# Token dispatch and return by indirect DMA in place of one-hot matrices and matmuls, in a two-layer transformer with routed experts

**Profile.** How to read it: one execution, slowest core, us unless ns; L and a number is a source line. 1 busy time by engine, 2 the same in 40 slices (tenths; PEclk the granted TensorE clock), 3 DMA queues, 4 the chain that set the end, 5 groups by cost and what they waited for, 6 DMA issues and landing times. The chain is left out here.

```text
span 2344.8 us, 27059 instructions
## 1 busy us (share of the span) xinstructions
PE 1662.7 (71%) x8032; PEld 795.8 (34%) x8032; DVE 1778.5 (76%) x4025; ACT 1330.0 (57%) x2853; POOL 419.1 (18%) x402
## 2 busy tenths in 40 slices
PE   2573763787688767887678767887688867856858
PEld 1121121122452226322462226322462226323527
DVE  1534789698968979698968989698968988489662
ACT  1240883478635785368635785368735785368322
POOL 0001122111300232012310132012310131024000
PEclk8795885799789878999799888899799878966979
DMA  5414121220462023420453023520354003311303
GB/s 102 84 45 76 20 52 23 44 23 1 111 137 43 1 61 104 98 28 1 97 121 73 0 61 105 99 28 1 92 118 77 0 1 104 75 12 37 115 0 95
DMA packets 145925, 138.76 MB, mean 59 GB/s; under 512 B 13208, under 2 KB 129256, under 8 KB 145768
## 3 DMA queue, kind: packets, MB, share of 16 engines
q1 hardware_dynamic: 145774, 136.99, 27.1%
HBM read 115.39 MB, written 21.04 MB: 58 GB/s over the span
## 5 line engine op out<-in xcount | busy, mean ns | idle before, releaser
L692 POOL TENSOR_TENSOR ranks<-back_arena 128x512 f32<-128x512 f32 x256 | 303.8, 1193 | 854.5 <-ACT back_arena L1165 743.5
L1315 DVE TENSOR_REDUCE mx<-PS 128x1 f32<-128x512 f32 x512 | 336.0, 684 | 145.9 <-PE PS L772 142.2
L1136 ACT ACTIVATE back_arena<-PS,ntrial 128x512 bf16<-128x512 f32 x512 | 362.0, 712 | 26.1 <-issue 21.7
L1079 ACT ACTIVATE front_arena<-PS 128x512 f32<-128x512 f32 x512 | 293.0, 613 | 141.5 <-PE PS L784 140.4
L867 PE MATMUL PS<-back_arena 96*128 96x512 bf16 x512 | 217.6, 457 | 128.8 <-ACT back_arena L1136 125.9
L772 PE MATMUL PS<-front_arena 120*128 120x512 f16 x512 | 215.9, 431 | 102.5 <-DMA front_arena<-parts 83.3
L1176 ACT ACTIVATE back_arena<-PS 128x512 f32<-128x512 f32 x256 | 148.7, 596 | 234.4 <-PE PS L931 233.1
L1024 PE MATMUL PS<-xeT,w 128*128 128x128 f32 x1536 | 241.4, 314 | 51.6 <-ACT ye L1214 32.5
L1556 DVE SCALAR_TENSOR_TENSOR back_arena<-PS,back_arena 128x512 f32<-128x512 f32 x256 | 167.4, 687 | 123.5 <-ACT back_arena L1176 121.7
L784 PE MATMUL PS<-front_arena 121*128 121x512 f16 x512 | 198.3, 405 | 67.8 <-DVE mx L1315 30.7
L1024 PEld LDWEIGHTS PS<-xeT,w 128*128 128x128 f32 x1536 | 219.5, 221 | 77.8 <-issue 52.5
(11 more groups left out here) (236 smaller groups left out, 2569.2 us busy)
## 6 DMA issues: line engine op xcount, KB each, us to landing
w<-in_L_ffn_w_kernel SPq DMA_DIRECT2D x128, 344.0 KB, 3.7
front_arena<-parts SPq DMA_DIRECT2D x48, 512.0 KB
wo<-in_L_ffn_wo_kernel SPq DMA_DIRECT2D x64, 320.0 KB, 4.0
parts<-front_arena SPq DMA_DIRECT2D x24, 768.0 KB, 4.6
back_arena<-parts SPq DMA_DIRECT2D x96, 128.0 KB, 6.3
front_arena<-parts SPq DMA_DIRECT2D x48, 128.0 KB
xin<-in_L_attn_x SPq DMA_DIRECT2D x8, 256.0 KB, 15.7
out<-xres SPq DMA_DIRECT2D x8, 256.0 KB, 6.6
```

The lines of the kernel that those rows point to most:

```text
L692: pool.tensor_tensor(work[:, j % 4, :], ranked[:, j % 4, :], far[:, j % 4, :], ALU.subtract).then_inc(rank_masked.sem, rank_masked.one())
L1079: act.activation(probs0[:, w % RING, :], bank(to[0]), ACT.Exp, scale=SCALE0).then_inc(prob0.sem, prob0.one())
L1136: act.activation(junk[:, n % 2, :], bank(4 + at % 2), ACT.Sign, scale=(1.0, FAR)[r], bias=ntrial[:, r, i:i + 1], accum_out=signs[:, r, i:i ...
L1315: dve.tensor_reduce(mx0[:, g:g + 1], bank(to[0]), AX.X, ALU.max).then_inc(tile_maxed.sem, tile_maxed.one())
```

**Old kernel.**

- time, median of 3 runs: 2340.09 us (2336.43 to 2347.21)
- the profiled execution's own time: 2346.52 us
- its span: 2344.8 us
- busy: TensorE matmul / weight load: 1662.7 (71%) / 795.8 (34%)
- busy: VectorE (DVE): 1778.5 (76%)
- busy: ScalarE (ACT): 1330.0 (57%)
- busy: GpSimd (POOL): 419.1 (18%)
- TensorE clock granted, mean share of full speed: 0.842
- matmuls on `disp`, all (L993): 88.7 us, 128 of them
- transposes of `comb`, all (L988): 47.8 us, 256 of them
- ScalarE copies to `combT`, all (L1203): 38.8 us, 64 of them

**Computes.**

```python
x = x + _L0_attn_ref(_layernorm(x), ...)
x = x + _L0_ffn_ref(_layernorm(x), ...)
x = x + _L1_attn_ref(_layernorm(x), ...)
x = x + _L1_ffn_ref(_layernorm(x), ...)

def _L1_ffn_ref(inputs, router_w, w0_kernel, w1_kernel, wo_kernel):   # G = 8 groups (batches), S = 512, M = 128, E = 8
    x = inputs.reshape(G, S, Mm)
    logits = jnp.einsum('GSM,ME->GSE', x, router_w)
    C = 128                                             # slots of each expert
    # idx1, idx2: best and second expert of a token; gate1, gate2: their softmax values
    # p1, p2: the token's place in its expert's queue; a place of C or more is dropped
    c1 = (gate1[..., None] * one_hot(idx1, Ed))[..., None] * one_hot(p1, C)[:, :, None, :]
    c2 = (gate2[..., None] * one_hot(idx2, Ed))[..., None] * one_hot(p2, C)[:, :, None, :]
    combine = c1 + c2
    dispatch = combine != 0
    expert_inputs = jnp.einsum('GSEC,GSM->EGCM', dispatch, x)
    layer_w0 = jnp.einsum('EGCM,EMH->EGCH', expert_inputs, w0_kernel)
    layer_w1 = jnp.einsum('EGCM,EMH->EGCH', expert_inputs, w1_kernel)
    hidden = jax.nn.gelu(layer_w0, approximate=True) * layer_w1       # H = 688
    expert_outputs = jnp.einsum('EGCH,EHM->EGCM', hidden, wo_kernel)
    return jnp.einsum('EGCM,GSEC->GSM', expert_outputs, combine)
```

**Modification.** The one-hot matrices, their transposes and both sorts of matmuls on them are gone. VectorE now computes two slot numbers for each token (1024 for a dropped one). GpSimd writes the token rows to a table `xe` in DRAM by eight indirect DMAs of 128 rows for each batch; SyncE loads the table back as `xe_rows`, TensorE transposes its eight tiles, and ScalarE copies them to `xeT`. Each expert's output is stored to a second table in DRAM; GpSimd fetches two rows for each token by eight more indirect DMAs, and VectorE adds them to the residual, weighted by the gates. The strings of `ORDER` are all new (of them only SyncE's and GpSimd's are shown).

```diff
 ORDER = {
     "SP": (
-        "f2 h1*3 p0*3 e3*5 f1 m2 p0*2 e3*4 h0"),
+        "h1 m3 p0*3 e3*9 f1 e3*2 m2 p0*2 e3*4 h0 e3 h0 e3 f1 h0"),
     "POOL": (
-        "p0 m3 m2*19 f1 m2*3 f1 m2*5 f1 m2*2 p0 m2*4 f1"),
+        "m2*2 m3 p0 m2*4 m3*2 m2*2 m3*2 m2*10 f1 m2 f1 m2*5 f1 p0 m2*8 e3*8 f1 m2 m1 m2*3"),
...
@@ -191,6 +189,8 @@
 
         parts0_dram = nc.dram_tensor("parts0", (2, 2 + NT, 128, S), F16, kind="Internal").ap()
         parts1_dram = nc.dram_tensor("parts1", (2, 3, 128, S), BF16, kind="Internal").ap()
+        xe_dram = nc.dram_tensor("xe", (SLOTS, D), F32, kind="Internal").ap()
+        ye_dram = nc.dram_tensor("ye_all", (SLOTS + 1, D), F32, kind="Internal").ap()
...
+        xe_rows = sb("xe_rows", [CAP, E1, D])
+        y_rows = sb("y_rows", [128, 2, NT, D])
+        slots = sb("slots", [128, 2, NT], U32)
...
-        combs = back_arena[:, 9216:11264]
-        comb = combs[:, 0:1024].rearrange("p (u s) -> p u s", u=2)
-        comb2 = combs[:, 1024:1536]
-        disp = combs[:, 1536:2048]
-        combT = back_arena[:, 11264:15360].rearrange("p (e s) -> p e s", e=E1)
...
@@ -510,6 +508,12 @@
             sp.dma_start(k1s[K1:K1 + 6, :, :], ones1_dram.rearrange("(a h c) f -> a h (c f)", a=6, h=H1)
                          ).then_inc(ones_rows.sem, ones_rows.dma())
 
+            sp.wait_ge(zero_ready.sem, 3)
+            sp.dma_start(xe_dram.rearrange("(e s) d -> s e d", e=E1), xe_rows[:]
+                         ).then_inc(slots_clear.sem, slots_clear.dma())
+            sp.dma_start(ye_dram[SLOTS:SLOTS + 1, :], xe_rows[0:1, 0, :]
+                         ).then_inc(slots_clear.sem, slots_clear.dma())
+
             def load_expert(n):
                 e, slot = n % E1, n % STREAM
                 ready = stream[slot]
...
@@ -592,6 +596,15 @@
                                      edge_parts[32 * w:32 * w + 32, part, :]
                                      ).then_inc(edge_rows.sem, edge_rows.dma())
 
+                yield
+                if b == 0:
+                    sp.wait_ge(slots_clear.sem, 32)
+                sp.wait_ge(xe_scattered.sem, xe_scattered.at(b + 1, 0))
+                if b:
+                    sp.wait_ge(xeT_psum.sem, xeT_psum.at(b, 0))
+                sp.dma_start(xe_rows[:], xe_dram.rearrange("(e s) d -> s e d", e=E1)
+                             ).then_inc(xe_loaded.sem, xe_loaded.dma())
+
             def experts(b):
                 for e in range(E1):
                     n = E1 * b + e
@@ -599,6 +612,12 @@
                     if n + STREAM < B * E1:
                         sp.wait_ge(ye_psum.sem, ye_psum.at(b, e + 1))
                         load_expert(n + STREAM)
+                    yield
+                    sp.wait_ge(ye_ready.sem, ye_ready.at(b, e + 1))
+                    if b and e == 0:
+                        sp.wait_ge(y_gathered.sem, y_gathered.at(b, 0))
+                    sp.dma_start(ye_dram[e * CAP:(e + 1) * CAP, :], ye[:, e, :]
+                                 ).then_inc(ye_stored.sem, ye_stored.dma())
                 yield
                 sp.wait_ge(out_ready.sem, out_ready.at(b, 1))
                 sp.dma_start(out[b].rearrange("(t p) d -> p t d", p=128), xres[1][:]
@@ -634,8 +653,6 @@
                                pattern=[[1, 128]], channel_multiplier=-1).then_inc(const_ready.sem, 1)
             pool.iota(iota8[:], [[1, E1]], base=0, channel_multiplier=0,
                       allow_small_or_imprecise_dtypes=True).then_inc(const_ready.sem, 1)
-            pool.iota(iotas[:], [[1, SLOTS // 2]], base=0, channel_multiplier=0,
-                      allow_small_or_imprecise_dtypes=True).then_inc(const_ready.sem, 1)
             pool.memset(mhalf[:], -0.5).then_inc(const_ready.sem, 1)
             pool.wait_ge(const_ready.sem, CONSTS)
             pool.wait_ge(w_ready.sem, W_LOADS)
...
@@ -693,8 +710,33 @@
                                                ).then_inc(rank_masked.sem, rank_masked.one())
                 yield
                 inverse_root(1, b, 0)
-
-            in_order(ORDER["POOL"], proj, after, mid)
+                for c in range(2):
+                    for t in range(NT):
+                        yield
+                        if b == 0:
+                            pool.wait_ge(slots_clear.sem, 32)
+                        else:
+                            pool.wait_ge(xe_loaded.sem, xe_loaded.at(b, 0))
+                        pool.wait_ge(xn_ready[1].sem, xn_ready[1].at(b, 1))
+                        pool.wait_ge(slots_ready.sem, slots_ready.at(b, c + 1))
+                        pool.indirect_dma_start(
+                            xe_dram, bass.IndirectOffsetOnAxis(ap=slots[:, c, t:t + 1], axis=0), xn[1][:, t, :], None,
+                            bounds_check=SLOTS - 1, oob_is_err=False
+                        ).then_inc(xe_scattered.sem, xe_scattered.dma())
+
+            def experts(b):
+                for c in range(2):
+                    for t in range(NT):
+                        yield
+                        pool.wait_ge(ye_stored.sem, ye_stored.at(b + 1, 0))
+                        if b:
+                            pool.wait_ge(out_ready.sem, out_ready.at(b, 0))
+                        pool.indirect_dma_start(
+                            y_rows[:, c, t, :], None, ye_dram, bass.IndirectOffsetOnAxis(ap=slots[:, c, t:t + 1], axis=0),
+                            bounds_check=SLOTS, oob_is_err=False
+                        ).then_inc(y_gathered.sem, y_gathered.dma())
+
+            in_order(ORDER["POOL"], proj, after, mid, experts)
 
         @block.tensor
         def _(pe):
...
@@ -759,7 +801,7 @@
                 if b >= 1:
                     pe.wait_ge(var1_ready.sem, var1_ready.at(b - 1, 1))
                 if b >= 3:
-                    pe.wait_ge(out_ready.sem, out_ready.at(b - 3, 1))
+                    pe.wait_ge(ye_ready.sem, ye_ready.at(b - 2, 0))
...
@@ -978,20 +1019,12 @@
                     if t < NT:
                         mm = pe.matmul(col, before_me[:], m12[:, t, :], start=(t == 0), stop=True)
                 mm.then_inc(count_psum.sem, count_psum.one())
-                for n in range(2 * NT):
-                    side, t = divmod(n, NT)
+                for side in range(2):
                     yield
-                    pe.wait_ge(comb_ready.sem, comb_ready.at(b, n + 1))
-                    if n >= 1:
-                        pe.wait_ge(combT_ready.sem, combT_ready.at(b, n))
+                    pe.wait_ge(xe_loaded.sem, xe_loaded.at(b + 1, 0))
                     for e in range(4):
-                        mm = pe.transpose(turned(7)[:, e, :], comb[:, n % 2, e * CAP:(e + 1) * CAP], ident[:])
-                    mm.then_inc(combT_psum.sem, combT_psum.one())
-                    pe.wait_ge(disp_ready.sem, disp_ready.at(b, n + 1))
-                    if n == NT:
-                        pe.wait_ge(xeT_ready.sem, xeT_ready.at(b, 1))
-                    pe.matmul(bank(6), xn[1][:, t, :], disp, start=(t == 0), stop=(t == NT - 1)
-                              ).then_inc(disp_used.sem, disp_used.one())
+                        mm = pe.transpose(turned(6 + side)[:, e, :], xe_rows[:, 4 * side + e, :], ident[:])
+                    mm.then_inc(xeT_psum.sem, xeT_psum.one())
 
             def experts(b):
                 def down(e):
@@ -1004,7 +1037,7 @@
 
                 yield
                 if b:
-                    pe.wait_ge(out_ready.sem, out_ready.at(b, 0))
+                    pe.wait_ge(ye_ready.sem, ye_ready.at(b, 0))
                 if b + 2 < B:
                     attended(b + 2)
                 pe.wait_ge(xeT_ready.sem, xeT_ready.at(b, 2))
...
@@ -1031,14 +1064,6 @@
                 yield
                 pe.wait_ge(gelu_ready.sem, gelu_ready.at(b, 2 * E1))
                 down(E1 - 1)
-                yield
-                pe.wait_ge(combT_ready.sem, combT_ready.at(b, 2 * NT))
-                pe.wait_ge(ye_ready.sem, ye_ready.at(b, E1))
-                for t in range(NT):
-                    for e in range(E1):
-                        mm = pe.matmul(turned(1)[:, t, :], combT[:, e, t * 128:(t + 1) * 128], ye[:, e, :],
-                                       start=(e == 0), stop=(e == E1 - 1))
-                mm.then_inc(out_psum.sem, out_psum.one())
 
             in_order(ORDER["PE"], proj, attend, after, mid, experts)
 
...
@@ -1194,23 +1219,19 @@
                 yield
                 act.wait_ge(logit_ready.sem, logit_ready.at(b, 1))
                 act.activation(rt[:, 1, :, :], rt[:, 0, :, :], ACT.Exp).then_inc(logit_exp.sem, logit_exp.one())
-                for n in range(2 * NT):
-                    side, t = divmod(n, NT)
+                for side in range(2):
                     yield
-                    act.wait_ge(combT_psum.sem, combT_psum.at(b, n + 1))
-                    if b and n == 0:
-                        act.wait_ge(out_psum.sem, out_psum.at(b, 0))
```

(70 more changed lines are left out.)

**Outcome.** Change in run time: -6.4%.

| | before | after |
|---|---|---|
| time, median | 2338.26 us (2331.87 to 2347.21, 4 runs) | 2190.43 us (2181.78 to 2195.37, 4 runs) |
| ratio | | 0.9361 (0.9317 to 0.9405) |
| span of the profiled execution | 2344.8 us | 2179.8 us |
| busy: TensorE / VectorE | 1662.7 / 1778.5 us | 1492.7 / 1644.8 us |
| busy: ScalarE / GpSimd | 1330.0 / 419.1 us | 1271.7 / 537.2 us |

The kernel is 6.4% faster, by about 149 us (0.0639 x 2338); 2240 us was forecast. The page of the kernel after: its busy line, its DMA queues and its new DMA issues.

The account below looks back on a forecast made before the run. VectorE, with waits in a fixed order around it, was taken to set the pace. From 2340 us, 108 us came off for six batches at 18 us and 10 us went back for waits: about 2240 us, range 2170 to 2350.

Parts of the forecast that it names:

- VectorE sets the pace: Mid-kernel: VectorE, busy 226 of about 270 us a batch, with waits in a fixed order around it, sets the pace.
- Each of six batches saves VectorE's 18 us, 108 us in all: Six batches of eight, one-hot work beside a full load: about 18 us each comes off almost whole, 108 us.
- TensorE's saving "follows VectorE's and does not add to it": TensorE loses combine (59.1 us in all), transposes and dispatch matmuls, gets eight transposes a batch; no gain beyond VectorE's.
- The order was taken only as a means to hide the DMAs: New instruction order: places the DMA chains beside other batches' work; no separate gain was given for it.
- The latency of the DMAs is hidden in the middle of the kernel: Mid-kernel: DMA chains stand beside other batches' work, so their latency, about 4.6 us a transfer, should be hidden.
- the 4.6 taken from the old stores: Scatter, load and transposes chain: each transfer takes about 4.6 us to land if it goes like the present stores.
- 10 us back for waits: Whole kernel: 10 us added back to the forecast time for waits.
- The rival, that GpSimd's block of gathers holds back the next ranking and makes 2390 us: GpSimd's stream: indirect DMAs of 3 us or more delay ranking 25 us or more a batch; about 2390 us; slower: 0.14.

**Why the prediction was right in its direction and too small.**

**Main cause.** The kernel became 149 us faster (ratio 0.9361) because the change takes work off VectorE and TensorE, the two engines whose work sets the length of a round (from one batch's entry into a stage to the next batch's), and because the new order of the instructions uses the room. With VectorE's one-hot operations alone put back into the new kernel, unused, it took 105 us more (ratio 0.981); with as much extra TensorE work as the change took away, 65 us more (0.964); with both, 175 us more (1.0108), slower than the old kernel. By the medians it is 100, 58 and 167 us. The round shrank from 263.1 to 239.1 us. How the 149 us divide between the two engines in the old kernel isn't shown, as the work was put back in the new order and not at its old places.

**VectorE sets the pace: right for the middle of a round only.** It was said to, with 226 us busy in a window of 270. The middle is the stretch between the load of the second attention's operands and the store of the next projections. There 18.1 us of VectorE's work put back lengthened it from 91.4 to 106.4 us.

**Each of six batches saves VectorE's 18 us, 108 us in all: the size was too small, and the reason was incomplete.** VectorE's busy time fell by 133.7 us in all, 16.7 a batch, close to the 18 reckoned. But the round lost 24.0 us, more than VectorE's work. As a price for VectorE's part alone the 108 us looks good, as putting it back cost 105. Part of that agreement is luck: the 105 us was measured in the new order, and in the old one the loss of both engines' work together was worth 62 to 89 us.

**TensorE's saving "follows VectorE's and does not add to it": this is the step that failed.** As much TensorE work as the change took away cost 65 us in the new kernel by itself, and by the medians 67 on top of VectorE's (2290.28 to 2357.19 us); the two together cost 175, about the sum. The prediction gave no reason for the nothing but the averages, TensorE busy for 205 and VectorE for 226 of 270 us. They hide the start of a round, mostly the first half of an attention of layer 0, in which TensorE was busy for 52 of 64 us: there 56 more matmuls, 10.4 us more busy, cost 8.1 us. In the middle 40 more cost 1.2 us, with the granted clock up from 0.87 to 0.94. What stays open is how much of this was TensorE's share of the gain: 17.4 of its 24.7 us of one-hot work a round stood in the middle of the old kernel and only 7.4 us, the combine, in the start.

**The order was taken only as a means to hide the DMAs: incomplete too.** With the new work in the old order, patched by hand, the kernel took 2274.65 us (ratio 0.9733), and 2253.97 (0.9618) once the final add stood later and no longer waited for the gathers. So about 60 us of the 149 came only with the new order. It moved some 9 us of VectorE's work each round out of the full middle stretch (VectorE busy 88% of it before) into the start (66%), which also has 9.4 us more of ScalarE's. That the move is what gives the 60 us is argued from these windows; no run moved it alone. With the one-hot work kept and its pieces placed by hand, the new order cost 62 to 81 us (ratios 1.0265 and 1.0348), so it wasn't a gain of its own there: it uses the room that the lost work leaves. Why VectorE idles for 23.3 of the 110.5 us of the middle in the old order with the new work stays open: no single wait explains it, the largest being 9.0 us for TensorE's tiles and 4.8 each for two others.

**The latency of the DMAs is hidden in the middle of the kernel: right.** VectorE waited for gathered rows once in the new kernel, 17.0 us at its end. The load of the table took 4.0 us to land and a store of outputs 3.8, near the 4.6 taken from the old stores. The trace has a landing time of 2.2 us (median) for a scatter of 128 rows of 512 bytes and 2.8 us for a gather. The Trainium skill's page "DMA: Bandwidth & Descriptors", in "Anatomy of one DMA — SWDGE (gpsimd) path", fits 2.0 us plus bytes at 436 GB/s, which makes an estimate of 2.15 us for 64 KB; the scatter agrees, the gather is 0.6 us above it.

**10 us back for waits: not seen in the rounds.** The one loss is at the end, where store, gathers and adds took 19.8 us in place of the combine's 11.0, so 8.8 us: about the size of the term, in another place.

**The rival, that GpSimd's block of gathers holds back the next ranking and makes 2390 us: it wasn't so.** It needed 3 us or more for each indirect DMA. Each took GpSimd 1.0 us and came 1.3 us after the last, so eight of them are over in about 10 us. GpSimd did wait 440.7 us ahead of the blocks, but it was busy for 25% of the span only, and VectorE waited for GpSimd's own results for 5.8 us in all, as in the old kernel.

**What to carry to other kernels.**

Where several batches are in flight in one fixed order, cut a round at its recurring transfers and read each stretch for itself: here extra work on VectorE lengthened the middle of a round and extra work on TensorE mostly its start, and the two costs added up (105 and 65 us against 175), though the averages (75% and 68% busy) named one of them. Taking work away may pay only in part until the order is made anew: the old order patched for the new work kept 62 of 149 us, and 89 after one more piece was moved. One-hot matrices on an engine that sets the pace were well exchanged here for indirect DMAs on a GpSimd that was busy for 18% of the time, with other batches' work to cover the chain of store, index and load. And work put back as a test should stand where the lost work stood, or its cost says what that engine's time is worth at another place.

**What the runs showed of the hardware.**

- An indirect DMA of 128 rows of 512 bytes holds GpSimd for 1.0 us, one after the other starts every 1.3 us, and it lands 2.1 to 3.5 us after its issue.
- A TensorE record is not the engine's cost: matmuls of 512 float16 columns have records of 0.38 us but start every 0.22 us, at a granted clock of 1.00 (2.4 GHz).
- TensorE's busy sum isn't a measure of work either, as it moves with the granted clock. With VectorE's work put back, the same 7200 matmuls were busy for 1537.9 us at a mean clock of 0.809, against 1492.7 at 0.837. And 384 more matmuls, 84 us by their spacing, raised the sum by only 40.7 us, at a clock of 0.858.
- On the spacing of 0.22 us, the Trainium skill's page "TensorE: Matmul & The Clock Gate", under "Back-to-back issue gap", has N / 2.4 + 2.5 ns for the isolated gap at the higher clock, 216 ns here, and about 131 ns for a stream of weight loads and matmuls of 512 columns. The lines of this case are such a stream, and they agree with the first figure and not with the second; the measurement decides.
- Repeated matmuls at the start of a round, where the granted clock was 0.97 before and 0.98 with them, cost nearly what they last (8.1 us for 10.4 us more busy). They cost next to nothing in the middle (1.2 us for 40 of them), where TensorE was busy for 70 of 91 us at 0.87 and the clock rose to 0.94.
